# Constant matmuls on TensorE in the waits of a two-layer FFN kernel's prologue

## The diff under test

TensorE multiplies the constant `ones` (128 by 128, float32) by itself at fixed places of the prologue: five times before its first slot, as soon as `ones` is set, and after listed slots a listed number of times. Up to slot 18 the product goes to the second bank of `up_ps`, from slot 19 on to a bank of `gate_ps`, after a wait for the seventh low part. Nobody reads the products. Nothing else changes.

```diff
+IDLE_FIRST = 5
+IDLE_AFTER = {0: 2, 2: 2, 3: 5, 9: 3, 16: 2, 17: 2, 18: 2, 19: 14, 28: 9, 30: 5, 32: 3, 34: 1, 36: 2, 38: 4}
...
+            def idle(n, bank):
+                for _ in range(n):
+                    pe.matmul(bank[:, 0:P], ones[:, :], ones[:, :], start=True, stop=True)
+
+            pe.wait_ge(const_ok, 5)
+            idle(IDLE_FIRST, up_ps[:, 1, :])
             pe.wait_ge(const_ok, 9)
             for slot in range(END):
...
                 for n in LOW_PE.get(slot, ()):
                     split_low(n)
+                if slot < 19:
+                    idle(IDLE_AFTER.get(slot, 0), up_ps[:, 1, :])
+                elif slot in IDLE_AFTER:
+                    pe.wait_ge(wlo_ok, 7)
+                    idle(IDLE_AFTER[slot], low_bank(6))
             pe.wait_ge(wflo_ok, 1)
             pe.wait_ge(wlo_ok, 3 * EXPERTS_BEFORE)
```

## What the kernel has to compute

```python
x = x + L0_ffn(L0_cond(x))   # L0_cond: tanh(x@W1+b1)@v scores, masked softmax over the sequence, pooling
                             # L0_ffn: layernorm, int8-like quantised 128->512, gelu, layernorm, quantised 512->128
x = x + L1_ffn(L1_cond(x))   # L1_cond: 8 experts + 1 shared, each Wd(silu(x@Wg) * (x@Wu)), 128->512->128, mixed
                             # L1_ffn: silu(y@wg.T) * (y@wu.T) @ wd.T, 128->384->128
```

## Baseline

| | |
|---|---|
| time, median of 3 runs (range) | 477.12 us (475.35 to 477.85) |
| profiled execution: its time, its span | 474.37 us, 472.5 us |
| PE busy | 427.6 us (90%), 1930 instructions |
| DVE, ACT, POOL busy | 310.6, 286.1, 181.8 us |
| mean granted TensorE clock | 0.964 of full speed |

### Profiler output for the unedited kernel

How to read it: one execution, slowest core, us unless ns; L and a number is a source line. 1 busy time by engine, 2 the same in 40 slices (tenths; PEclk the granted TensorE clock), 3 DMA queues, 4 the chain that set the end, 5 groups by cost and what they waited for, 6 DMA issues and landing times.

```text
span 472.5 us, 6126 instructions
## 1 busy us (share of the span) xinstructions
PE 427.6 (90%) x1930; PEld 317.8 (67%) x1934; DVE 310.6 (66%) x645; ACT 286.1 (61%) x489; POOL 181.8 (38%) x201
## 2 busy tenths in 40 slices
PE   5974598989987999989899999989899999999995
PEld 2632466857665767767577867767577888888885
DVE  3579568688886466676866665676876664554643
ACT  5267665777687356467577456467577465555542
POOL 8021153346443432434452732434452434435330
PEclk9998599999989999999989999999989999999998
DMA  7422032011000000000000000000000000000001
GB/s 239 121 92 88 22 89 63 28 52 38 1 0 1 24 0 0 2 22 2 0 0 1 24 0 1 1 22 2 1 1 1 0 1 1 1 0 1 1 0 46
DMA packets 14768, 11.73 MB, mean 25 GB/s; under 512 B 1424, under 2 KB 11920, under 8 KB 14736
## 3 DMA queue, kind: packets, MB, share of 16 engines
q1 hardware_dynamic: 14496, 11.32, 8.0%
q10 hardware_dynamic: 240, 0.02, 0.0%
HBM read 10.28 MB, written 1.05 MB: 24 GB/s over the span
## 4 chain that ended last, share of the span: by engine, by line
PE 51%; DVE 13%; ACT 12%; issue 7%; POOL 0%; ACTq 0%; DVEq 0%
PE down_ps L1128 6%; PE down_ps L1129 5%; PE down_ps L1130 5%; PE gate_ps L1128 5%; PE up_ps L1128 5%; PE up_ps L1130 5%; PE up_ps L1129 5%; PE gate_ps L1130 5%; PE gate_ps L1129 5%; DVE silu L925 4%; ACT h_hi L616 3%; ACT silu L622 2%; DVE hid L885 1%; ACT L622 1%; DVE lnx L838 1%
## 5 line engine op out<-in xcount | busy, mean ns | idle before, releaser
L525 POOL TENSOR_TENSOR h_lo<-silu,h_hi 128x512 fp32r<-128x512 f32 x102 | 136.1, 1336 | 190.2 <-ACT h_hi L616 190.2
L616 ACT ACTIVATE h_hi<-silu 128x512 fp32r<-128x512 f32 x156 | 98.4, 631 | 115.5 <-DVE silu L925 114.0
L925 DVE TENSOR_TENSOR silu<-silu,up_ps 128x512 f32<-128x512 f32 x156 | 106.6, 684 | 92.6 <-PE up_ps L1130 61.6
L622 ACT ACTIVATE silu<-gate_ps 128x512 f32<-128x512 f32 x156 | 91.6, 587 | 26.3 <-PE gate_ps L1130 18.5
L1128 PE MATMUL up_ps<-xT_hi,wx_hi 128*128 128x512 f32 x144 | 60.8, 422 | 9.0 <-DVE silu L925 9.0
L1128 PE MATMUL gate_ps<-xT_hi,wx_hi 128*128 128x512 f32 x140 | 62.2, 444 | 4.2 <-ACT silu L622 4.2
L913 DVE TENSOR_TENSOR h_lo<-silu,h_hi 128x512 fp32r<-128x512 f32 x54 | 37.2, 688 | 34.3 <-ACT h_hi L616 34.0
L1129 PE MATMUL up_ps<-xT_lo,wx_hi 128*128 128x512 f32 x144 | 58.1, 404 | 0.0
L1130 PE MATMUL up_ps<-xT_hi,wx_lo 128*128 128x512 f32 x144 | 58.1, 403 | 0.0
L1128 PE MATMUL down_ps<-h_hi,wx_hi 128*128 128x512 f32 x144 | 58.0, 402 | 0.0
L1129 PE MATMUL down_ps<-h_lo,wx_hi 128*128 128x512 f32 x144 | 57.4, 399 | 0.0
(11 more groups left out here) (205 smaller groups left out, 633.9 us busy)
## 6 DMA issues: line engine op xcount, KB each, us to landing
stage<-in_L_cond_Wg SPq DMA_DIRECT2D x8, 256.0 KB, 3.1
stage<-in_L_cond_Wu SPq DMA_DIRECT2D x8, 256.0 KB, 2.7
stage<-in_L_cond_Wd SPq DMA_DIRECT2D x8, 256.0 KB, 3.1
xin<-in_x SPq DMA_DIRECT2D x4, 256.0 KB, 2.8
out<-x_all SPq DMA_DIRECT2D x4, 256.0 KB, 2.3
x_all<-in_L_ffn_w SPq DMA_DIRECT2D x2, 256.0 KB, 3.4
b_bc<-in_L_ffn_b SPq DMA_DIRECT2D x1, 256.0 KB, 5.1
g_bc<-in_L_ffn_ln_g SPq DMA_DIRECT2D x1, 256.0 KB, 5.5
```

The costliest lines, as they stand in the source:

```text
L525: pool.tensor_tensor(h_lo[:, g % RING, :], prod[:, g % 3, :], h_hi[:, g % RING, :].bitcast(F32), ALU.subtract).then_inc(lo_pool_ok, 1)
L616: act.activation(h_hi[:, g % RING, :], prod[:, g % 3, :], ACT.Copy).then_inc(hi_ok, 1)
L622: act.activation(silu[:, g % 3, :], gate_ps[:, g % 2, :], ACT.Silu).then_inc(silu_ok, 1)
L925: dve.tensor_tensor(prod[:, g % 3, :], silu[:, g % 3, :], up_ps[:, g % 2, :], ALU.mult)\
```

## Timing with the edit

Faster: a run takes 1.4% less time than it did.

| | before | after |
|---|---|---|
| time, median (executions) | 476.24 us (4) | 469.33 us (4) |
| range | 472.9 to 477.85 us | 468.17 to 469.42 us |
| ratio, 95% interval | | 0.9861 (0.9821 to 0.9902) |
| profiled execution: its time, its span | 474.37, 472.5 us | 468.17, 465.9 us |
| mean granted TensorE clock | 0.964 | 0.985 |

The change took 6.9 us off in these executions. Run twice more beside fresh executions of the kernel before, it gave 0.9913 (0.9879 to 0.9947) and 0.9902 (0.9864 to 0.994), medians of 471.44 and 471.06 us against 474.66 and 474.87: 3.2 and 3.8 us. The ratios leave out one disturbed execution, in the first of these two repeats, which its median still counts and in which its profile fell. So the gain is certain and its size is not one number; the first four executions were at its favourable end.

What follows compares the result with a forecast made beforehand. Layer 0 of the first tile, a chain across VectorE, ScalarE and TensorE, sets the prologue's end; expert matmuls then keep TensorE about full. Savings 0.6 + 1.0 + 1.3 - 0.5 = 2.4 us give 474.7 us, range 472.0 to 478.2.

Steps and rivals of the forecast that it cites:

- the early part: Score matmul of the first tile and its neighbours in the prologue: 1.3 us saved, 0.8 of it on the matmul's first pass.
- The prediction's condition: Early prologue: the 1.3 us saving holds if the five multiplications before slot 0 warm the clock by the score matmul.
- The late part: Prologue's last transposes and second-layer matmuls, 0.6 us saved; first six expert matmuls, 1.0 of 1.2 us counted.
- The overrun: Multiplications in prologue waits where counts are tight: 0.5 us taken off the gain; each costs about 0.26 us.
- The prediction's way to the other side: Longest prologue wait: clock falls anyway, 14 multiplications take twice as long, slot 28 comes 3.3 us later, 480.4 us; slower 0.10.
- Nearly all of which should shift the end: Whole kernel: nearly all of the 2.4 us summed for the prologue should show as an earlier end.

## Looking back

### Why the prediction was wrong

**The main cause of the measured outcome** is TensorE's clock in the prologue, which the multiplications raise from 1.2 to 2.4 GHz on a chain that has nothing to hide behind. With the change as made the first expert product, with which the prologue ends, came 4.92 us earlier in one profile (55.06 instead of 59.98 us) and 4.02 in another. In one profile with ten instead of five multiplications after slot 3 the granted clock stayed at 1.00 from 5 us to the end of the prologue, as the lengths confirm (score matmul 1.02 us, pooling 1.16), and that product came 6.43 us earlier, at 53.55 us. The time fell from 476.24 to 469.33 us; in repeats, with more executions, by 3.2 and 3.8 us. With only the multiplications up to slot 3 kept it fell by 2.0 us, with only those from slot 9 on by 1.2 (472.64 and 473.5 against 474.66 us).

**Forecast: 2.4 us, 474.7 us, range 472.0 to 478.2.** The direction and the mechanism (TensorE at the lower clock on the chain, raised by work in its waits) were right; 469.33 us lie 2.7 us under the range. In the repeats the medians, 471.44 and 471.06 us, lie under it too, but there the kernel before took 474.66 and 474.87 us and not 477.12, and the gain was 0.8 and 1.4 us over the forecast. What failed is a size, and the first four executions showed it larger than the later ones.

**The step that failed: the size of the early part, put at 1.3 us.** It measured 3.23 us at the first quantised chunk of layer 0 in the first profile and 2.33 in another; with the early multiplications alone it was 4.71. The prediction counted the score matmul, 1.85 (the row has 1.89) against 1.05 us, and its neighbours, and put nothing for what comes after them. Where the score row is copied the lead was 1.45 us (8.84 instead of 10.29 us), about what it had counted; the other 1.78 us came behind: the lead was 2.53 us at the first exponential and 3.23 at the first quantised chunk. The profile's clock row hides this stretch: it reads 1.00 until the first change of level in the record, but the lengths show the lower level up to about 25 us. The masks of a bank took 1.03 us there and 0.61 at the upper level, and each eight records of pooling 2.09 and 1.93 us where the upper level, in the profile with ten multiplications, gave 1.16. In the first profile of the changed kernel the clock had fallen again before the pooling (2.09 us), so even 3.23 us is not all that was there. The prediction's condition, that the first five multiplications warm the clock by the score matmul, held in that profile (1.02 us). The Trainium skill, page "TensorE: Matmul & The Clock Gate", Part 1 on the HAM clock gate, says that "the default state is throttled, and activity releases the throttle". The trace agrees: the prologue of the kernel before begins at the lower level (the score matmul takes 1.89 us there, 1.05 later).

**The late part, 0.6 us for the quantised chunks and 1.0 for the first expert matmuls, was right.** From the first quantised chunk to the first expert product took 28.26 us before and 26.57 with the change, 1.69 us less: 0.55 up to ScalarE's copy of the transposed result (24.45 us behind the first chunk before, 23.90 after), 1.14 from there on. The copy before and after:

```profile
56.17 0.60 ACT L611 ACTIVATE xT_hi<-bank_b 128x512 fp32r<-128x512 f32 x1 [2.40 <-PE bank_b L1123]
```

```profile
52.39 0.60 ACT L614 ACTIVATE xT_hi<-bank_b 128x512 fp32r<-128x512 f32 x1 [2.04 <-PE bank_b L1126]
```

With the late multiplications alone it took 26.57 as well, with the early alone 28.47. It is the one part of the gain that is the same, within 0.01 us, in each of these profiles that has the late multiplications.

**The overrun, put at 0.5 us.** In the profiles of the change as made none was seen to hold the chain. The five ahead of slot 0 took 2.50 us, at the lower level, and yet the first transposes started at 3.90 us, against 3.72 before the change and 3.88 with no multiplications ahead of them; the 14 in the longest wait took 3.29 us, 0.235 us each where the prediction had 0.26. The prediction's way to the other side, multiplications at twice the length that hold a slot back, is real: in a second profile with ten after slot 3 the clock was down, they took 3.93 us instead of 2.39, and with a later start of their own the matmul behind them came 2.7 us later, though its input was ready at the same time.

**"Nearly all of which should shift the end"** missed a term. The clock also falls after the prologue has ended, and where it does so differs from one execution to the next. The lead of 4.92 us at the first product was 6.31 us in tile 1, because at the end of tile 0 (the seventh expert product of tile 1 is where it was read) a wait of TensorE, 2.51 us before the change and 2.40 after it, was followed by the lower level in one profile and not in the other. First the kernel before, then the changed one, in their timelines:

```profile
150.97 0.38 PE L1111 MATMUL bank_b<-ident_bf,q 128*128 128x128 bf16 x4 [2.51 <-ACT q2T L606]
...
153.06 0.63 PE L1130 MATMUL up_ps<-xT_hi,wx_lo 128*128 128x512 f32 x1
```

```profile
146.21 0.38 PE L1114 MATMUL bank_b<-ident_bf,q 128*128 128x128 bf16 x4 [2.40 <-ACT q2T L609]
...
148.57 0.40 PE L1133 MATMUL down_ps<-h_hi,wx_lo 128*128 128x512 f32 x1
```

With the early multiplications alone the clock fell soon after the prologue instead, and a lead of 4.50 us came down to 2.13 within tile 0 and to 0.66 in tile 1. Why it falls in one execution and not in another is not settled here. That executions differ is shown: the kernel before ran in spans from 471.1 to 476.3 us, the changed one from 465.4 to 470.3; and with ten multiplications after slot 3 the first product came at 53.55 us in one profile and at 56.32 in another, by the clock alone. The same page of the Trainium skill says in Part 1, of the warm-up at the start, "it's run-variable". The trace agrees: right behind the same five first multiplications the score matmul took 1.02, 1.05, 1.32 and 1.52 us in four profiles.

Of the measured 6.6 us between the two profiled spans, 3.23 are the early part, 1.69 the late part, 1.4 the fall that was missing at the end of tile 0 (6.31 less 4.92), and some 0.3 come at the end, from a cause left open. The 1.4 us were no part of the forecast and are luck as far as it goes. Whether the change itself favours them is open: the other profile of the changed kernel gained as much there (4.02 to 5.43 us), the two with ten multiplications gained next to nothing over the end of tile 0 (5.81 to 5.90, and 2.02 to 2.03).

### What to carry to other kernels

Judge TensorE's clock at the start of a kernel by the length of an instruction that comes again later, not by the clock row, which reads 1.00 until the record has its first change. Where a chain of small steps leaves TensorE waiting, its own short matmuls on that chain may be running at half speed, and constant matmuls in the waits can buy that back; count them for the upper level, and reckon that at the lower level they take about twice as long (five took 2.50 us there, 1.28 at the upper) and can hold the chain. A gain by the clock is a gain on average: read it from many executions, and from several profiles.

### What the hardware showed unexpectedly

- One program on one core differs by almost 3 us from execution to execution through the clock alone: the two profiles of the kernel with ten multiplications after slot 3 had the score row ready at the same time (its last step at 13.82 and 13.81 us) and the first pooled sum at 19.33 and 22.08 us.
- The clock fell without a long wait ahead of it: in one profile with ten multiplications after slot 3 it fell at about 9.5 us, and the longest wait of TensorE between its first instruction and then was 0.52 us.
- It did not always fall after a wait, or not at once: 2.40 us at the end of tile 0 left it at 1.00 in one profile, and 4.05 us in the prologue of the kernel before were still followed by a burst at full clock (0.40 us for four transposes), with the fall after it.
